# An MLP computed by seven block products with 16-bit scaled parts, in an attention and MLP kernel on one core

## The chip, the cores and the metric

The kernel runs on one core of a Trainium2 chip. The metric is the device time in microseconds. A span is the time from the first to the last instruction of the profiled execution.

## The reference

Batch 16, 256 tokens, width 512. Two attention layers, then the MLP, which the change touches:

```python
attn_out = attn_out @ out_w + out_b + residual
out = rmsnorm(attn_out, postnorm_w)            # x * rsqrt(mean(x^2) + 1e-6) * w
out = jax.nn.gelu(out @ mlp_w1 + mlp_b1) @ mlp_w2 + mlp_b2    # 512 -> 2048 -> 512
return out + residual
```

Everything is float32, for 4096 tokens in all.

## The kernel before

`build` runs two stages one behind the other, each a block of five engine programs with semaphores between them.

`stage_a` is the attention, 16 batch elements of 32 units. The order of the work is written out by hand: the table `FILL` names for each unit what is done beside the scores (projections, the first layer, loads and stores), and every engine walks through the same table in `run`. Functions `fill` of each engine do the named piece: SP's `fill` (from L463 on) issues DMAs, among them the transposes of the probabilities (L463) that TensorE's `weigh` (L661 to L665) reads; VectorE's `fill` follows behind `peak` (L889). The stage leaves its result in the DRAM scratches `mid_scratch` and `lat_scratch` and the squares' sums in `ssq`.

`stage_b` is the MLP, in 8 tiles of 512 tokens (`TILES`). Each float32 operand is the sum of a rounded part and a rest (`_hi`, `_lo`), and a product is three matmuls (`SPLIT3`). Per tile: `norm` on VectorE scales the loaded tokens, TensorE's `turn` transposes them (L1099), ScalarE and VectorE split them into `hT`. Then for each of 16 feature blocks f, `up` (L1111) makes 12 matmuls of 512 columns, ScalarE applies the GELU (L1158), VectorE's `split` makes `g_hi` and `g_lo` (L1208, L1210), and `down` (L1121) makes 12 matmuls of 512 columns into four banks that add up over f. TensorE runs `up(f)`, then `down(f - 1)`. At the end VectorE adds the residual (L1225), to which GpSimd has added the bias (L1255), and SP stores. The weights are loaded, scaled and split in eight groups during the first tile (`weights`, L1169, L1171, L1232, L1236); `w1_raw` and `w2_raw` have three buffers.

## Time and profile before

| | us |
|---|---|
| median of 3 runs | 2134.03 (2131.35 to 2138.36) |
| the profiled execution | 2126.3 |
| its span | 2124.2 |
| TensorE busy | 1922.1 (90%) |
| VectorE busy | 1096.9 (52%) |
| ScalarE busy | 955.6 (45%) |
| GpSimd busy | 919.3 (43%) |

The attention stage takes the span's first 1366 us, the MLP the other 758. In the names of the profile PE is TensorE, PEld its weight loads, DVE VectorE, ACT ScalarE, POOL GpSimd, and SPq the queue of SyncE that issues the DMAs. Buffer numbers are left out of the names, so `b_bank` is any of the MLP's eight banks. Idle time of an engine that isn't on the path to the end costs nothing; how the mean TensorE clock stands is the column PEclk (1.00 is full speed).

### The profile page before, as it was taken

What the parts mean: (1) busy time and instruction counts of PE and PEld (TensorE: products, weight loads), DVE (VectorE), ACT (ScalarE), POOL (GpSimd) and SP (SyncE); (2) the same over time, 40 slices, a digit from 0 to 9 for tenths busy, and PEclk for the clock granted to TensorE, in tenths of its full rate; (3) what the DMA queues carried; (4) which work ended last, traced back from release to release, by engine and by line L of the source; (5) the groups of instructions that cost most, each with busy time, mean ns of one, the idle gap of its engine ahead of it and who ended that gap; (6) DMA issues with size and microseconds to landing.
All of it is one profiled execution on the core that took longest, in us unless ns stands there. A gap on an engine that the chain in (4) does not pass through costs nothing. (4 is left out here: it accounts for less than half of the span.)

```text
span 2124.2 us, 41445 instructions
## 1 busy us (share of the span) xinstructions
PE 1922.1 (90%) x16012; PEld 1665.1 (78%) x16012; DVE 1096.9 (52%) x1768; ACT 955.6 (45%) x1554; POOL 919.3 (43%) x548
## 2 busy tenths in 40 slices
PE   3898898998998998998998997489999999999998
PEld 2787887887887887887887887478888888888887
DVE  3466667666666667666666665255232322223232
ACT  3466666666656666666666665242111111111111
POOL 1367667667667667667667666201110101001010
PEclk8999999999999999999999998599999999999999
DMA  3276876766666666666676666640110101101010
GB/s 114 62 138 122 151 147 128 148 138 132 145 138 126 145 144 128 145 142 128 139 148 123 144 128 126 158 156 23 40 60 0 59 0 59 55 4 59 0 40 20
DMA packets 577414, 215.81 MB, mean 102 GB/s; under 512 B 536208, under 2 KB 540752, under 8 KB 577360
## 3 DMA queue, kind: packets, MB, share of 16 engines
q1 hardware_dynamic: 577360, 215.08, 46.1%
q8 instruction: 35, 0.57, 0.1%
q14 instruction: 19, 0.16, 0.0%
HBM read 55.66 MB, written 25.17 MB: 38 GB/s over the span
## 5 line engine op out<-in xcount | busy, mean ns | idle before, releaser
L387 POOL TENSOR_TENSOR prob_s<-prob,prob_s 128x1024 f16<-128x1024 f32 x256 | 544.5, 2143 | 243.8 <-ACT prob_s L381 156.8
L767 ACT ACTIVATE prob<-bank_s,nmax 128x512 f32<-128x512 f32 x512 | 320.3, 686 | 213.7 <-DVE nmax L889 211.9
L1158 ACT ACTIVATE g<-b_bank,b1c 128x512 f32<-128x512 f32 x128 | 88.1, 688 | 609.2 <-PE b_bank L1111 609.2
L889 DVE TENSOR_REDUCE nmax<-bank_s 128x2 f32<-128x1024 f32 x256 | 306.4, 1215 | 45.4 <-PE bank_s L646 45.1
L1255 POOL TENSOR_TENSOR res<-res,b_row 128x512 f32<-128x512 f32 x32 | 46.2, 1475 | 645.4 <-DMA res<-lat_scratch 645.4
L1208 DVE CAST g_hi<-g 128x512 fp32r<-128x512 f32 x128 | 57.1, 446 | 487.3 <-ACT g L1158 487.3
L1121 PE MATMUL b_bank<-w_hi,g_hi 128*128 128x512 f32 x512 | 202.5, 395 | 0.2 <-DVE g_lo L1210 0.2
L1121 PE MATMUL b_bank<-w_hi,g_lo 128*128 128x512 f32 x512 | 202.5, 396 | 0.0
L1121 PE MATMUL b_bank<-w_lo,g_hi 128*128 128x512 f32 x512 | 202.2, 395 | 0.0
L381 ACT ACTIVATE prob_s<-prob 128x1024 f16<-128x1024 f32 x192 | 201.3, 1059 | 0.0
L665 PE MATMUL bank<-vs,pT 128*128 128x98 bf16 x1536 | 152.9, 209 | 0.0
L663 PE MATMUL bank<-vs,pT 128*128 128x66 bf16 x2048 | 147.8, 195 | 0.0
L661 PE MATMUL bank<-vs,pT 128*128 128x98 bf16 x512 | 108.9, 213 | 42.2 <-DMA pT<-prob_s 42.2
L1111 PE MATMUL b_bank<-hTn_hi,w_hi 128*128 128x512 f32 x512 | 141.3, 398 | 5.7 <-DVE hTn_lo L1199 5.7
L1111 PE MATMUL b_bank<-hTn_hi,w_lo 128*128 128x512 f32 x512 | 140.9, 397 | 0.0
L1111 PE MATMUL b_bank<-hTn_lo,w_hi 128*128 128x512 f32 x512 | 140.4, 396 | 0.0
L970 POOL TENSOR_TENSOR vs<-v_rest,one 128x512 bf16<-128x512 f32 x64 | 66.6, 1041 | 144.3 <-DVE v_rest L869 144.2
L1111 PEld LDWEIGHTS b_bank<-hTn_hi,w_hi 128*128 128x128 f32 x512 | 96.5, 189 | 29.4 <-DVE hTn_lo L1199 6.0
L1111 PEld LDWEIGHTS b_bank<-hTn_hi,w_lo 128*128 128x128 f32 x512 | 96.7, 189 | 23.5
L1111 PEld LDWEIGHTS b_bank<-hTn_lo,w_hi 128*128 128x128 f32 x512 | 96.5, 188 | 23.4
L1121 PEld LDWEIGHTS b_bank<-w_hi,g_hi 128*128 128x128 f32 x512 | 96.0, 187 | 23.7 <-DVE g_lo L1210 0.7
L1121 PEld LDWEIGHTS b_bank<-w_hi,g_lo 128*128 128x128 f32 x512 | 96.0, 187 | 23.5
(155 smaller groups left out, 4252.2 us busy)
## 6 DMA issues: line engine op xcount, KB each, us to landing
ctx_raw<-in_ctx_in SPq DMA_DIRECT2D x16, 512.0 KB, 4.6
x_raw<-in_x SPq DMA_DIRECT2D x16, 512.0 KB, 5.2
lat_scratch<-lat SPq DMA_DIRECT2D x16, 512.0 KB, 3.1
lat_b<-lat_scratch SPq DMA_DIRECT2D x16, 512.0 KB, 4.2
mid_scratch<-lat_b SPq DMA_DIRECT2D x16, 512.0 KB, 3.9
mid<-mid_scratch SPq DMA_DIRECT2D x8, 1024.0 KB, 7.8
w_raw<-in_w SPq DMA_DIRECT2D x16, 512.0 KB, 5.0
res<-lat_scratch SPq DMA_DIRECT2D x8, 1024.0 KB, 5.7
```

Source lines behind the costliest of these rows:

```text
L381: engine.activation(hi, raw, ACT.Copy).then_inc(round_a, 1)
L387: engine.tensor_tensor(prob_s[:, p % SLOTS, :, 1, :], prob[:, p % SLOTS], prob_s[:, p % SLOTS, :, 0, :], ALU.subtract).then_inc(low_at(b, ...
L661: pe.matmul(bank_o[:, o:o + VW], hi[:, 0, :], v[:, 0, :], start=True, stop=False)
L663: pe.matmul(bank_o[:, o:o + LW], lo[:, t, :], v[:, t, 0:LW], start=False, stop=False)
L665: mm = pe.matmul(bank_o[:, o:o + VW], hi[:, t, :], v[:, t, :], start=False, stop=(t == TB - 1))
L767: act.activation(prob[:, p % SLOTS, i, :], bank_s[:, u % G, :], ACT.Exp, bias=nmax[:, u:u + 1]).then_inc(s_exp, 1)
L889: dve.tensor_reduce(nmax[:, 2 * p:2 * p + 2], bank_s[:, p % 2 * 2:p % 2 * 2 + 2, :], AX.X, ALU.max, negate=True).then_inc(s_max, 1)
L970: pool.tensor_tensor(v[:, :, V0 + D:V0 + 2 * D], val, one[:, 0:1].to_broadcast([P, N]).rearrange("p (a d) -> p a d", d=D), ALU.mult).then_ ...
L1111: mm = pe.matmul(bank_d[f % 4][:, :], w1_s[wp][:, hc, f * P:(f + 1) * P], hT[mp][:, hc, :], start=(i == 0 and hc == 0), stop=(i == 2 and h ...
L1121: mm = pe.matmul(bank_o[j][:, :], g_s[gp][:, f % 2, j * P:(j + 1) * P], w2_s[wp][:, f, :], start=(f == 0 and i == 0), stop=(f == FB - 1 an ...
L1158: act.activation(g[:, f % 2, :], bank_d[f % 4][:, :], ACT.Gelu_apprx_tanh, bias=b1c[:, f:f + 1]).then_inc(gelu_done, 1)
L1208: dve.tensor_copy(g_s[0][:, f % 2, :], g[:, f % 2, :]).then_inc(g_rounded, 1)
```

## The change

Only `stage_b` is written anew; `stage_a` gets two pieces in its table.

- **Block products.** A tile is 256 tokens (16 tiles of four steps, 512 features a step). In a step both matrices are cut into 2 x 2 blocks, and their product is made from seven block products (`PRODUCTS`), with sums of blocks ahead of them and sums of the products behind. `up(t, j)` makes 84 matmuls of 128 columns, `down(t, j)` 42 of 256. TensorE runs `up(j)`, then `down` of two steps earlier.
- **16-bit parts.** Operands are scaled by powers of two and split into two float16 parts. The powers come from the weights' greatest magnitudes, which `wL` (a load of 512 KB in each batch element) and `wM` (a reduction of it on VectorE) find during `stage_a`, and from `peaks` and `levels` at the start of `stage_b`.
- **Sums of blocks.** GpSimd makes four sums of 256 columns per step for the GELU's output (`gelu_sums`), four per tile for the hidden state (`hidden_sums`), and for each of the eight weight blocks four of 512 (`weight_sums1`, `weight_sums2`). ScalarE makes the upper parts (`gelu_round`, `hidden_round`, `high`, `high_sums`), VectorE the lower ones (`gelu_rest`, `hidden_rest`, `low`).
- **Sums of products.** Each step ScalarE copies the first block product (`first_of_up`), and VectorE adds the seven in four operations (`gather`). It waits for `up_filled`, which TensorE raises at the third, fifth and seventh product. The last operation raises `u_added`, which the next `up` and the GELU wait for. `results` does the same for `down` once a tile, in step 1 of the next.
- **Transposes.** The hidden state's two parts are turned by two DMA transposes per tile (`transposes`, on SP) and no longer by TensorE.
- **First tile.** In each of its first three steps the two weight blocks of the next step are scaled, summed and split.

The diff, cut to its core. In `low` VectorE makes 1024, 512 and 2048 elements of lower parts from SBUF; `scale1`, `scale2`, `high` and `high_sums` are ScalarE activations of four times 512, 2048, 1024 + 512, and 2048 elements.

```diff
+HALF = N
+STEPS = F // HALF
+TILES = B
...
+FILL[6] = FILL[6] + ["wL"]
+FILL[10] = FILL[10] + ["wM"]
...
+                elif name == "wL":
+                    after(sp, part_read, b)
+                    if b < B // 2:
+                        sp.dma_start(w_part[:], w1[b // 2 * P:(b // 2 + 1) * P, b % 2 * 2 * N:(b % 2 + 1) * 2 * N]
+                                     ).then_inc(part_loaded, 16)
...
+                elif name == "wM":
+                    dve.wait_ge(part_loaded, b * 16 + 16)
+                    dve.tensor_reduce(wmax[:, bass.ds(b, 1)], w_part[:, :], AX.X, ALU.max,
+                                      apply_absolute_value=True).then_inc(part_read, 1)
...
+        PRODUCTS = ((6, 0, 0), (0, 1, 1), (1, 4, 4), (2, 3, 3), (3, 5, 5), (4, 6, 2), (5, 2, 6))
...
+            def load_mid(t):
+                after(sp, h_lo, t)
+                sp.dma_start(mid[:], tokens(mid_dram, t)).then_inc(mid_loaded, 16)
+            def transposes(t):
+                sp.wait_ge(h_lo, t + 1)
+                after(sp, up_filled, 3 * STEPS * (t - 1))
+                for v in range(2):
+                    sp.dma_start_transpose(hT[:, t % 2, v], h16[:, v].rearrange("p o n -> p (o n)")
+                                           ).then_inc(turned, 16)
+            def load_res(t):
+                after(sp, stored, 16 * t)
...
+            def store(t):
+                sp.wait_ge(out_ready, 3 * t + 3)
                 sp.dma_start(tokens(out, t), res[:]).then_inc(stored, 16)
...
+            load_mid(0)
...
+            weights(0)
+            weights(1)
+            transposes(0)
+            weights(2)
+            weights(3)
+            for t in range(TILES):
+                if t + 1 < TILES:
+                    load_mid(t + 1)
+                if t:
+                    store(t - 1)
+                load_res(t)
+                if t + 1 < TILES:
+                    transposes(t + 1)
+            store(TILES - 1)
...
+            def up(t, a, j):
+                if j == 0:
+                    pe.wait_ge(turned, t * 32 + 32)
+                if isinstance(t, int) and t == 0:
+                    pe.wait_ge(w1_lo, j + 1)
+                after(pe, u_added, t * (4 * STEPS) + 4 * j)
+                for pos, wo, ho in PRODUCTS:
+                    for i in range(2):
+                        for n, (wp, hp) in enumerate(SPLIT3):
+                            for c in range(2):
+                                m = c * C + i * P
+                                mm = pe.matmul(up_ps[:, pos, i * P:(i + 1) * P], w1_c[:, j, wp, wo, m:m + P],
+                                               hT[:, a, hp, 2 * ho + c, :], start=(n == 0 and c == 0),
+                                               stop=(n == 2 and c == 1))
+                    if pos == 6:
+                        mm.then_inc(up_first, 1)
+                    elif pos in (1, 3, 5):
+                        mm.then_inc(up_filled, 1)
+            def down(t, j):
+                pe.wait_ge(g_lo, t * STEPS + j + 1)
+                if isinstance(t, int) and t == 0:
+                    pe.wait_ge(w2_lo, j + 1)
+                if j == 0:
+                    after(pe, o_added, t * 4)
+                for pos, go, wo in PRODUCTS:
+                    for n, (gp, wp) in enumerate(SPLIT3):
+                        for i in range(2):
+                            mm = pe.matmul(down_ps[:, pos, :], g16[:, j % 2, gp, go, i * P:(i + 1) * P],
+                                           w2_c[:, j, wp, wo, i * C:(i + 1) * C],
+                                           start=(j == 0 and n == 0 and i == 0 and pos % 2 == 0),
+                                           stop=(j == STEPS - 1 and n == 2 and i == 1 and pos in (1, 3, 5, 6)))
+                    if pos == 6 and j == STEPS - 1:
+                        mm.then_inc(down_first, 1)
+                mm.then_inc(down_done, 1)
+            def tile(t, a, first=False):
+                for j in range(STEPS):
+                    up(t, a, j)
+                    if j >= 2:
+                        down(t, j - 2)
+                    elif not first:
+                        down(t - 1, j + 2)
...
+            def hidden_round(t):
+                act.wait_ge(normed, t * 2 + 2)
+                after(act, turned, t * 32)
+                act.activation(h16[:, 0, 0:2], mid[:, 0, :], ACT.Copy)
+                act.activation(h16[:, 0, 2], mid[:, 1, C:2 * C], ACT.Copy).then_inc(h_hi, 1)
+                act.wait_ge(t_added, t * 4 + 4)
+                act.activation(h16[:, 0, 3:7], t_sum[:], ACT.Copy).then_inc(h_hi, 1)
+            def first_of_up(t, j):
+                act.wait_ge(up_first, t * STEPS + j + 1)
+                after(act, u_added, t * (4 * STEPS) + 4 * j)
+                act.activation(first_up[:, :], up_ps[:, 6], ACT.Copy).then_inc(first_copied, 1)
...
+            def gelu(t, j):
+                act.wait_ge(u_added, t * (4 * STEPS) + 4 * j + 4)
+                after(act, g_lo, max(j - 1, 0) if isinstance(t, int) and t == 0 else t * STEPS + j - 1)
+                for r in range(2):
+                    for i in range(2):
+                        f = 4 * j + 2 * r + i
+                        ins = act.activation(g[:, j % 2, 2 * r:2 * r + 2, i * P:(i + 1) * P],
+                                             u[:, 2 * r:2 * r + 2, i * P:(i + 1) * P], ACT.Gelu_apprx_tanh,
+                                             bias=b1c[:, f:f + 1], scale=up_inv[:, 0:1])
+                ins.then_inc(gelu_done, 1)
+            def gelu_round(t, j):
+                act.wait_ge(gelu_done, t * STEPS + j + 1)
+                after(act, down_done, max(j - 1, 0) if isinstance(t, int) and t == 0 else t * STEPS + j - 1)
+                act.activation(g16[:, j % 2, 0, 0:3], g[:, j % 2, 1:4], ACT.Identity, scale=g_scale[:, 0:1]).then_inc(g_hi, 1)
+                act.wait_ge(g_added, t * (4 * STEPS) + 4 * j + 4)
+                act.activation(g16[:, j % 2, 0, 3:7], g_sum[:], ACT.Identity, scale=g_scale[:, 0:1]).then_inc(g_hi, 1)
...
+            def tile(t, first=False, more=True):
+                for j in range(STEPS):
+                    if first and j + 1 < STEPS:
+                        scale1(j + 1)
+                        high(j + 1, w1_c, blocks1, w1_scaled, w1_lo, w1_hi)
+                        scale2(j + 1)
+                        high_sums(j + 1, w1_c, w1_sum, w1_added, w1_hi)
+                    first_of_up(t, j)
+                    gelu(t, j)
+                    if j == 1 and not first:
+                        first_of_down(t - 1)
+                    gelu_round(t, j)
+                    if first and j + 1 < STEPS:
+                        high(j + 1, w2_c, blocks2, w2_scaled, w2_lo, w2_hi)
+                        high_sums(j + 1, w2_c, w2_sum, w2_added, w2_hi)
+                    if j == 1 and more:
+                        hidden_round(t + 1)
+            hidden_round(0)
...
+            def hidden_rest(t):
+                dve.wait_ge(h_hi, t * 2 + 1)
+                dve.tensor_tensor(h16[:, 1, 0:2].rearrange("p o n -> p (o n)"), mid[:, 0, :],
+                                  h16[:, 0, 0:2].rearrange("p o n -> p (o n)"), ALU.subtract)
+                dve.tensor_tensor(h16[:, 1, 2], mid[:, 1, C:2 * C], h16[:, 0, 2], ALU.subtract)
+                dve.wait_ge(h_hi, t * 2 + 2)
+                dve.tensor_tensor(h16[:, 1, 3:7], t_sum[:], h16[:, 0, 3:7], ALU.subtract).then_inc(h_lo, 1)
...
+            def gather(ps, first, added, base, filled=None):
+                if filled is not None:
+                    dve.wait_ge(up_filled, filled + 1)
+                dve.tensor_tensor(u[:, 1:5:3], both_of(first[:, :]), ps[:, 0:2], ALU.add).then_inc(added, 1)
+                dve.wait_ge(added, base + 1)
+                if filled is not None:
+                    dve.wait_ge(up_filled, filled + 2)
+                dve.tensor_tensor(u[:, 5:7], both_of(u[:, 4]), ps[:, 2:4], ALU.add).then_inc(added, 1)
+                dve.wait_ge(added, base + 2)
+                dve.tensor_tensor(u[:, 3], u[:, 6], ps[:, 2], ALU.add).then_inc(added, 1)
+                if filled is not None:
+                    dve.wait_ge(up_filled, filled + 3)
+                dve.tensor_tensor(u[:, 0:3:2], u[:, 5:7], ps[:, 4:6], ALU.add).then_inc(added, 1)
+            def up_sums(t, j):
+                dve.wait_ge(first_copied, t * STEPS + j + 1)
+                if j == 2:
+                    after(dve, out_ready, t * 3)
+                after(dve, gelu_done, t * STEPS + j)
+                gather(up_ps, first_up, u_added, t * (4 * STEPS) + 4 * j, t * (3 * STEPS) + 3 * j)
+            def gelu_rest(t, j):
+                dve.wait_ge(g_hi, t * (2 * STEPS) + 2 * j + 1)
+                dve.scalar_tensor_tensor(out=g16[:, j % 2, 1, 0:3], in0=g[:, j % 2, 1:4], scalar=g_scale[:, 0:1],
...
+                dve.wait_ge(g_hi, t * (2 * STEPS) + 2 * j + 2)
+                dve.scalar_tensor_tensor(out=g16[:, j % 2, 1, 3:7], in0=g_sum[:], scalar=g_scale[:, 0:1],
+                                         in1=g16[:, j % 2, 0, 3:7], op0=ALU.mult, op1=ALU.subtract).then_inc(g_lo, 1)
+            def results(t, gelus):
+                dve.wait_ge(down_done, t * STEPS + STEPS)
+                dve.wait_ge(o_copied, t + 1)
+                dve.wait_ge(gelu_done, gelus)
+                gather(down_ps, first_down, o_added, t * 4)
...
+            def tile(t, first=False, more=True):
+                for j in range(STEPS):
+                    if first and j + 1 < STEPS:
+                        low(j + 1, w1_c, w1_sum, blocks1, w1_hi, w1_lo)
+                    up_sums(t, j)
+                    if j:
+                        gelu_rest(t, j - 1)
+                    elif not first:
+                        gelu_rest(t - 1, STEPS - 1)
+                    if first and j + 1 < STEPS:
+                        low(j + 1, w2_c, w2_sum, blocks2, w2_hi, w2_lo)
+                    if j == 0 and more:
+                        norm(t + 1)
+                    if j == 1 and not first:
+                        results(t - 1, t * STEPS + 2)
+                    if j == 2 and more:
+                        hidden_rest(t + 1)
...
+            def gelu_sums(t, j):
+                a21, a11, a12, a22 = (g[:, j % 2, i] for i in range(4))
+                base = t * (4 * STEPS) + 4 * j
+                pool.wait_ge(gelu_done, t * STEPS + j + 1)
+                after(pool, g_lo, t * STEPS + j)
+                pool.tensor_tensor(g_sum[:, 0], a21, a22, ALU.add).then_inc(g_added, 1)
+                pool.tensor_tensor(g_sum[:, 2], a11, a21, ALU.subtract).then_inc(g_added, 1)
+                pool.wait_ge(g_added, base + 1)
+                pool.tensor_tensor(g_sum[:, 1], g_sum[:, 0], a11, ALU.subtract).then_inc(g_added, 1)
+                pool.wait_ge(g_added, base + 3)
+                pool.tensor_tensor(g_sum[:, 3], a12, g_sum[:, 1], ALU.subtract).then_inc(g_added, 1)
...
+            def tile(t, first=False, more=True):
+                for j in range(STEPS):
+                    if first and j + 1 < STEPS:
+                        weight_sums1(j + 1)
+                    gelu_sums(t, j)
+                    if first and j + 1 < STEPS:
+                        weight_sums2(j + 1)
+                    if j == 0 and more:
+                        hidden_sums(t + 1)
+                    if j == STEPS - 1:
+                        residual(t)
```

## Rows read from the trace of the kernel before

**Rows 1.** Windows: stretch, its length, busy us (instructions) per engine, PEclk, DMA share, GB/s.

```profile
100.00:1365.00 1265.00, 1129.94 (x12439) 1023.10 (x12435) 824.52 (x1319) 792.14 (x1298) 850.25 (x498) 0.96 0.68 137
...
1476.00:1567.00 91.00, 91.00 (x401) 73.47 (x399) 25.59 (x44) 12.63 (x21) 5.69 (x4) 1.00 0.10 35
```

**Rows 2.** The chain that ended last, in the MLP: start us, us, what.

```profile
1387.27 7.69 PE b_bank L1111 x24
...
1475.60 5.58 PE b_bank L1121 x24
```

**Rows 3.** Timeline of TensorE at 704 to 707: start us, us, engine, line, operation, operands.

```profile
704.84 0.29 PE L663 MATMUL bank<-vs,pT 128*128 128x66 bf16 x4
704.96 0.29 PE L665 MATMUL bank<-vs,pT 128*128 128x98 bf16 x3
...
705.14 0.28 PE L663 MATMUL bank<-vs,pT 128*128 128x66 bf16 x4
...
706.51 0.63 PE L575 MATMUL bank<-kvw_hi,hT_lo 128*128 128x256 f32 x4
706.98 0.63 PE L575 MATMUL bank<-kvw_lo,hT_hi 128*128 128x256 f32 x4
```

**Rows 4.** Groups by form on VectorE: count, busy us and mean ns, idle before.

```profile
L889 DVE TENSOR_REDUCE nmax<-bank_s 128x2 f32<-128x1024 f32 x256 | 306.4, 1215 | 45.4 <-PE bank_s L646 45.1
...
L1225 DVE TENSOR_TENSOR res<-b_bank,res 128x512 f32<-128x512 f32 x32 | 22.0, 691 | 8.2 <-PE b_bank L1121 8.0
...
L1232 DVE SCALAR_TENSOR_TENSOR w_lo<-w_raw,pw,w_hi 128x256 fp32r<-128x256 f32 x32 | 14.4, 512 | 11.4 <-ACT w_hi L1171 11.4
...
L945 DVE SCALAR_TENSOR_TENSOR qw_lo<-w_raw,qw_hi 128x2048 fp32r<-128x2048 f32 x1 | 2.3, 2293 | 1.1 <-ACT qw_hi L791 1.1
```

**Rows 5.** Groups by form on ScalarE.

```profile
L381 ACT ACTIVATE prob_s<-prob 128x1024 f16<-128x1024 f32 x192 | 201.3, 1059 | 0.0
...
L735 ACT ACTIVATE q_flat_hi<-bank,qbc 128x256 fp32r<-128x256 f32 x64 | 27.1, 481 | 26.7 <-PE bank L575 26.7
...
L791 ACT ACTIVATE qw_hi<-w_raw 128x2048 fp32r<-128x2048 f32 x1 | 1.9, 1902 | 0.0
```

**Rows 6.** GpSimd's lines L1255 and L980: duration ns min/median/max, first and last start.

```profile
L1255 POOL TENSOR_TENSOR res<-res,b_row x32: 1282/1468/2277, 1432.9 to 2044.4; 128x512 f32<-128x512 f32 x32
...
L980 POOL TENSOR_TENSOR turn_lo<-x_raw,turn_hi x16: 2346/2347/2361, 22.6 to 1200.2; 128x1024 fp32r<-128x1024 f32 x16
```

**Rows 7.** Timeline of VectorE and of GpSimd at 714.

```profile
713.91 0.69 DVE L869 TENSOR_TENSOR v_rest<-bank,vs 128x512 f32<-128x512 f32 x1 [1.88 <-ACT vs L744]
...
714.68 1.04 POOL L970 TENSOR_TENSOR vs<-v_rest,one 128x512 bf16<-128x512 f32 x1 [3.21 <-DVE v_rest L869]
```

**Rows 8.** Timeline of both, 1431 to 1440, and two undisturbed VectorE operations (1383, 1560).

```profile
1383.60 1.22 DVE L1236 TENSOR_TENSOR w_lo<-w_raw,w_hi 128x1024 fp32r<-128x1024 f32 x1
...
1432.93 6.45 POOL L1255 TENSOR_TENSOR res<-res,b_row 128x512 f32<-128x512 f32 x4 [78.87 <-DMA res<-lat_scratch]
...
1434.49 2.30 DVE L1236 TENSOR_TENSOR w_lo<-w_raw,w_hi 128x1024 fp32r<-128x1024 f32 x1
1436.72 1.51 DVE L1208 CAST g_hi<-g 128x512 fp32r<-128x512 f32 x1
...
1560.43 0.43 DVE L1208 CAST g_hi<-g 128x512 fp32r<-128x512 f32 x1 [4.45 <-ACT g L1158]
```

**Rows 9.** DMA: SP's time to issue (ns min/median/max); issues with KB and us to landing.

```profile
L463 SPq DMA_TRANSPOSE pT<-prob_s x256: 1317/2013/4772, 94.5 to 1345.0; - x128
...
pT<-prob_s SPq DMA_TRANSPOSE x256, 4.5
```

**Rows 10.** Waits of TensorE in the attention stage: us in total, times, longest us.

```profile
PE bank L661 <- DMA pT<-prob_s: 42.2, 33, 4.1
```

**Rows 11.** Timeline: the first instruction of the MLP stage on ScalarE, SP's last.

```profile
1367.70 1.28 ACT L1146 ACT_TABLE_LOAD   x1 [2.46 <-PEq L209]
...
2119.50 0.39 SPq L1069 DMA_DIRECT2D result<-res  x1
```

## What the change should do to the time

> **What bounds the kernel now.** I read the windows first. In the attention stage (100 to 1365 us) TensorE is busy for 1129.9 of 1265 us, and no other engine for more than 850; in the MLP one tile of 512 tokens is a window of 91 us in which TensorE is busy for all 91, VectorE for 25.6, ScalarE for 12.6 and GpSimd for 5.7 [rows 1]. The chain of waits then says the same of the MLP: it is nothing but TensorE, 24 matmuls of 512 columns in 5.58 us, 233 ns each [rows 2]. So in the MLP only fewer or cheaper matmuls help, and every other engine has room to spare. The stage begins at 1367.7 and its first matmul at 1387.3 [rows 2, 11]. After the last sum the store is issued at 2119.5 and the span ends at 2124.2, 4.7 us later [rows 11].
>
> **TensorE's part of the change.** A step is a quarter of the features for 256 tokens, so there are 64. Before, 512 tokens took 384 matmuls of 512 columns (89.4 us) plus the transposes, 91 us, or 45.5 us per 256 tokens [rows 1, 2]. After, a step has 7 x 2 x 3 x 2 = 84 matmuls of 128 columns (up) and 7 x 3 x 2 = 42 of 256 (down), each with its own weight load. Nearest are the attention's products, also 16-bit with a 128x128 load for every matmul: eight (four of 66 and four of 98 columns, 656 in all) start every 0.30 us, the 66s about 30 ns apart and the 98s 44, so 0.43 ns a column and little else [rows 3]. That gives 57 ns for 128 columns and 112 for 256: up 4.8 us, down 4.7, a step of **9.5 us**, a tile of 38.0. The lower end is 2.4 GHz and 3 ns a matmul (9.3 a step); the upper is the 32-bit rows' 0.47 us for four of 256, 118 ns (9.9) [rows 3]. The transposes leave TensorE for the DMA queue.
>
> The Trainium skill, TensorE: Matmul & The Clock Gate, section Back-to-back issue gap, speaks against this change: it gives about 81 ns per matmul where every matmul of 128 columns has its load. By it, up would be 6.8 us and a tile 46. The row has shorter matmuls, with a load each, at 37 ns; I go by the row, and keep that case below.
>
> **The other engines form a ring.** This is the term that decides. gelu_sums(j) on GpSimd waits for g_lo of j-1 (g_sum has one buffer); gelu_rest(j-1), which gives it, stands on VectorE behind up_sums(j), which waits for first_of_up(j) on ScalarE, and that stands behind gelu_round(j-1), which waits for gelu_sums(j-1). TensorE isn't in this ring. Once round:
> - G, the gather: 512 elements from PSUM 0.69 us twice, each waited for (0.06), 256 in 0.35, 512 in 0.69 [rows 4]: 2.5.
> - R, gelu_rest: 768 and 1024 elements with both inputs in SBUF; 1024 take 1.2 alone [rows 4, 8]: 0.8 + 1.2 = 2.0.
> - P, gelu_sums: four of 256 elements. GpSimd has 1282 ns at least for 512 and 2347 for 1024, so 2.08 ns an element and 0.22 us besides [rows 6]: 0.75 each, 3.05 with a wait. The row is of 512, so I bound it: 0.55 if nothing is fixed (2.3), 0.95 if it shares (3.8).
> - A, the second round, 1024 with a scale: 1.04; F, the copy of 256: 0.4 [rows 5].
> - three hand-overs of 0.08 to 0.1 (VectorE ends at 714.60, GpSimd starts at 714.68) [rows 7]: 0.3.
> Sum **9.3 us**, as good as TensorE's own 9.5.
>
> Some of a tile's extra work lies on the ring. hidden_round(t+1) stands on ScalarE between gelu_round(1) and first_of_up(2), with 512, 256 and 1024 elements: 0.48 + 0.27 + 0.95 = 1.7 [rows 5]. norm(t+1) and hidden_rest(t+1) start on VectorE just as gelu_sums of steps 0 and 2 starts. The two engines get in each other's way: beside GpSimd a VectorE operation of 1024 took 2.30 us, not 1.22, a cast of 512 1.51, not 0.43, and the four GpSimd sums 6.45 us, not 4 x 1.28 = 5.1 [rows 4, 6, 8]. VectorE ran for about 2.5 us in that time, and GpSimd lost 1.3, so I charge GpSimd with half of VectorE's work: norm (two of 512, each like the cast's 0.43 [rows 8], of which 0.3 works) 0.3, hidden_rest (0.53 + 0.27 + 1.07 = 1.9) 1.0. results(t-1) starts two us after a gather and is through 4.2 us later, before the ring comes back to VectorE: nothing, as long as down(3) is done. A tile by the ring is 4 x 9.3 + 1.7 + 1.3 = **40.2 us**; TensorE waits 2.2 us in it.
>
> The Trainium skill, SBUF — State Buffer, section Who interferes with whom, has VectorE operations with two SBUF inputs and GpSimd reads exclude each other, the second one blocked until the first ends. VectorE's rows agree; GpSimd's loss of 1.3 us for 2.5 is only half of that. By the rule the ring would be 41.3.
>
> **The transposes.** h_lo is written by hidden_rest(t+1), 2.0 + 3.3 us after the gather of step 2; then SP issues two DMA transposes of 7/8 of the attention's size. One takes 4.5 us to land and SP 2.0 to issue [rows 9]: together 6.0 (issued behind one another) to 8.4 (run singly); I take 7.2. From one tile's first product to the next: 5.75 + 9.7 + 11.0 + 5.3 + 7.2 = 39.0 us. This isn't later than the ring, but only just. The loads of `mid` and of the residual have a tile's time.
>
> **The first tile.** It prepares the weights as it goes, one block for each step, and nearly in series: gelu_sums (5.1 from the gather) -> weight_sums2, 4 x 1.28 (+0.9 beside VectorE's low) = 6.0 -> rounding 2048 elements, 1.9 -> scale1, 1.6 -> weight_sums1, 6.0 -> 1.9 -> low 2.3 -> gather 2.5, with waits 27.7 [rows 4 to 6, 8]. The first time hidden_sums(1) waits for norm(1), behind low: 31.3; the second time hidden_round lies in it: 29.4; then 25.1 to the landed transposes of tile 1. Before the first gather: raw weights at 1378, the chain of the first block to 1390, the second block's to 1408. So tile 1's first product starts at 1408 + 31.3 + 29.4 + 25.1 = 1494. A tile took 127 us of which only 40 are its own. Before, this cost 20.
>
> **The attention stage** gets 16 loads of 512 KB and 16 reductions of 1024 elements (1.2 us [rows 4]). SP's issue of the load stands ahead of a transpose, and the reduction ahead of VectorE's later peaks. TensorE waited for transposes only 42 us in all [rows 10], and stage and VectorE have room. Bounds: -5 (the order shifts luckily) to 16 x (1.2 + 1.4) = 42. I take 10, near the low end, since TensorE's row is at 89%.
>
> **The sum.** 1494, and 6 to the first gather, 3 more for a clock that fell to its 1.2 GHz level in TensorE's waiting (the start of the stage before shows that level too: 24 matmuls in 7.69 us, not 5.6 [rows 2]): 1503. 15 tiles x 40.2 = 603, less the last one's ring and its extras (12.3): 2093 for the last gather. Then R, P, A, 1.2, the last down 4.7, its gather 2.6, 1.6, the store 4.7: 21. 2114 + 10 = 2124 of span, the same as 2124.2. The profiled run took 2126.3, the median is 2134.0, 7.7 above; the same offsets give **2134 us**.
>
> **Rivals.**
> - Ring cheaper: 256 elements on GpSimd in 0.55 us, so the ring is 8.5 and the transposes or TensorE (38.0 to 39.0) bound a tile; 15 x 1.7 = 26 less, with a free attention stage 36: about 2103. For it: small operations were never seen on GpSimd. Against it: two sizes there agree on a fixed part.
> - Ring longer, slower than before: GpSimd's 256 elements at 0.95, or full exclusion. The ring has 9.7 to 10.1 in place of 9.3, a tile 42.2: 2134 + 30 = 2164. It decides from 40.4 us a tile on. For it: GpSimd's median for 512 is 1468, not 1282 [rows 6], and each hand-over counts 60 times.
> - Transposes run singly and beside the residual load, 9.5 us: a tile 41.3, 2150.
> - The attention stage pays in full: 2166.
> - A matmul of 128 columns with its load takes 81 ns: 15 x 6 us on top: 2220.
>
> **How the numbers follow.** Chances: forecast 0.40 (its own range 2118 to 2150), ring cheaper 0.28, ring longer 0.15, transposes 0.07, attention 0.07, dear matmuls 0.03. 0.3% is 6.4 us, about what a measurement can tell here. Of the forecast's 0.40, 0.12 fall below 2127.6, 0.17 within, 0.11 above 2140.4. So faster 0.40, same 0.18, slower 0.42. The range reaches into both sides: 2096 to 2170.
>
> **What would show it.** Right: TensorE's columns at 57 ns, its busy share of an MLP tile near 94%; a tile of 256 tokens at 40.2; TensorE waiting mostly for VectorE's u at a step's start; GpSimd's 256-element sums at 0.75 us; tile 1's first product 127 us after the stage's start; attention longer by 10. Wrong: a tile at 38 with no waits (ring off the path), waits for DMA hT at a tile's start (transposes), GpSimd's sums outside 0.6 to 0.85, or a first tile outside 110 to 145.

## The result and the profile after

The changed kernel takes 2155.07 us (median of 4 runs, 2151.82 to 2161.84), the kernel before 2133.84 beside it: ratio 1.011, interval 1.0089 to 1.0131. It is slower by 1.1%. The time lies in the predicted range, but the forecast was no change. Runs taken at different times have their own runs of the kernel before beside them, and their ratios go by those. The profiled execution took 2151.82 us.

The page of the changed kernel: span, busy times, and the shares of the whole span that the chain that ended last spends on each engine.

```profile
span 2150.0 us, 52815 instructions
...
PE 1811.1 (84%) x20879; PEld 1654.3 (77%) x20879; DVE 1359.4 (63%) x2008; ACT 1191.4 (55%) x1910; POOL 1213.8 (56%) x900
...
DVE 11%; POOL 9%; issue 8%; ACT 5%; DMA 1%; PE 1%; DVEq 0%; ACTq 0%; SPq 0%; POOLq 0%
```

TensorE is busy for 111 us less than before and the time is longer. In the MLP the chain was nothing but TensorE [rows 2]; now the chain, which reaches back over about the MLP stage (35% of the span), has TensorE for 1% of the span, and VectorE, GpSimd and ScalarE for 25%. The windows say where (columns as in [rows 1]):

```profile
100.00:1365.00 1265.00, 1133.69 (x12383) 1025.85 (x12383) 842.42 (x1330) 789.32 (x1292) 847.64 (x498) 0.95 0.68 143
1380.00:1520.00 140.00, 37.74 (x423) 35.63 (x423) 73.23 (x73) 67.22 (x80) 65.11 (x53) 0.62 0.29 86
1520.00:2100.00 580.00, 534.52 (x7177) 500.91 (x7178) 373.09 (x509) 277.20 (x452) 260.93 (x314) 1.00 0.26 62
```

Up to 1365 us the attention stage's busy times are within some 2% of those before [rows 1], though the MLP stage starts at 1379.4 in this profile and not at 1367.7. The first tile fills 140 us, in which no engine is busy for more than 73. Behind it TensorE is at 92%. Before, a tile of 512 tokens had it at 100% [rows 1].

One tile in the timeline of the changed kernel (TensorE, VectorE, GpSimd, ScalarE, SP; start us, us, engine, line, operation, in brackets the idle time before and what ended it):

```profile
1643.02 4.86 PE L1177 MATMUL up_ps<-hTc,w_c 128*128 128x128 f16 x84 [3.08 <-DMA hTc<-h]
1647.72 4.75 PE L1194 MATMUL down_ps<-w_c,g 128*128 128x256 f16 x42
1652.31 4.85 PE L1177 MATMUL up_ps<-hTc,w_c 128*128 128x128 f16 x84
...
1671.42 4.86 PE L1177 MATMUL up_ps<-hTc,w_c 128*128 128x128 f16 x84 [0.40 <-DVE u L1403]
...
1682.91 4.86 PE L1177 MATMUL up_ps<-hTc,w_c 128*128 128x128 f16 x84 [2.04 <-DMA hTc<-h]
...
1642.06 1.28 DVE L1417 SCALAR_TENSOR_TENSOR g<-g_sum,g_scale,g 128x1024 f16<-128x1024 f32 x1
1647.97 0.69 DVE L1394 TENSOR_TENSOR u<-first_up,up_ps 128x512 f32<-128x512 f32 x1 [4.63 <-PE up_ps L1177]
...
1649.84 0.68 DVE L1403 TENSOR_TENSOR u<-u,up_ps 128x512 f32<-128x512 f32 x1
...
1673.40 0.69 DVE L1371 TENSOR_TENSOR h<-mid,h 128x512 f16<-128x512 f32 x1
1674.01 0.95 DVE L1373 TENSOR_TENSOR h<-mid,h 128x256 f16<-128x256 f32 x1
1674.88 1.75 DVE L1375 TENSOR_TENSOR h<-t_sum,h 128x1024 f16<-128x1024 f32 x1
...
1643.48 0.73 POOL L1515 TENSOR_TENSOR g_sum<-g 128x256 f32<-128x256 f32 x1 [6.40 <-DVE g L1417]
...
1645.66 0.72 POOL L1520 TENSOR_TENSOR g_sum<-g,g_sum 128x256 f32<-128x256 f32 x1
...
1673.63 1.04 POOL L1515 TENSOR_TENSOR g_sum<-g 128x256 f32<-128x256 f32 x1 [8.33 <-DVE g L1417]
1674.64 0.90 POOL L1516 TENSOR_TENSOR g_sum<-g 128x256 f32<-128x256 f32 x1
1675.51 1.70 POOL L1518 TENSOR_TENSOR g_sum<-g_sum,g 128x256 f32<-128x256 f32 x1
1677.29 0.73 POOL L1520 TENSOR_TENSOR g_sum<-g,g_sum 128x256 f32<-128x256 f32 x1
...
1646.41 1.15 ACT L1263 ACTIVATE g<-g_sum,g_scale 128x1024 f16<-128x1024 f32 x1 [2.12 <-POOL g_sum L1520]
1647.47 0.36 ACT L1240 ACTIVATE first_up<-up_ps 128x256 f32<-128x256 f32 x1
...
1635.73 3.72 SPq L1134 DMA_TRANSPOSE hTc<-h  x2
...
1676.66 3.67 SPq L1134 DMA_TRANSPOSE hTc<-h  x2
```

A tile takes 40.9 us (the transposes are issued every 40.92 us, from 1594.83 to 2044.89). A step of TensorE alone is 1652.31 - 1643.02 = 9.29, so four are 37.1. Once round the ring, in its order: GpSimd's four sums, ScalarE's rounding, the copy of the first product, VectorE's gather, its rest. The gather starts at 1647.97, 0.1 us after up's last matmul has ended (1647.88), so the sums that may begin at the third product begin behind the seventh. The trace puts this one wait down to TensorE, whose end and the copy's (1647.83) are 0.05 us apart; for the next three gathers (1657.57, 1668.81, 1679.59) it names the copy. So it is the copy that the sums wait for, and the copy stands behind the rounding.

TensorE's own list of waits from 1500 to 2150 (us in total, times, longest) names something else:

```profile
PE up_ps L1177 <- DMA hTc<-h: 46.0, 15, 12.2
PE up_ps L1177 <- DVE u L1403: 10.8, 12, 1.4
PE down_ps L1194 <- DVE g L1417: 2.9, 2, 2.5
```

Which of the two sets the tile is what the first runs ask.

### The profile page after: what moved, and what is told of

It reads as the page before. It is cut to its first block and busy times, and to the rows that moved or that the text cites. A ratio compares the mean times of both kernels' runs of the same rounds, so it can differ in the third digit from the quotient of the medians.

```text
span 2150.0 us, 52815 instructions
## 1 busy us (share of the span) xinstructions
PE 1811.1 (84%) x20879; PEld 1654.3 (77%) x20879; DVE 1359.4 (63%) x2008; ACT 1191.4 (55%) x1910; POOL 1213.8 (56%) x900
## 5 line engine op out<-in xcount | busy, mean ns | idle before, releaser
L1177 PE MATMUL up_ps<-hTc,w_c 128*128 128x128 f16 x5376 | 321.1, 223 | 139.1 <-DVE u L1403 75.4
L1177 PEld LDWEIGHTS up_ps<-hTc,w_c 128*128 128x128 f16 x5376 | 313.3, 100 | 148.2 <-issue 104.7
L1194 PE MATMUL down_ps<-w_c,g 128*128 128x256 f16 x2688 | 305.5, 273 | 2.9 <-DVE g L1417 2.9
L1194 PEld LDWEIGHTS down_ps<-w_c,g 128*128 128x128 f16 x2688 | 261.0, 98 | 33.2 <-DVE g L1417 3.5
L1515 POOL TENSOR_TENSOR g_sum<-g 128x256 f32<-128x256 f32 x64 | 52.5, 821 | 371.6 <-DVE g L1417 315.3
L1253 ACT ACTIVATE g<-u,b1c,up_inv 128x256 f32<-128x256 f32 x256 | 132.8, 589 | 184.4 <-DVE u L1403 184.4
L1263 ACT ACTIVATE g<-g_sum,g_scale 128x1024 f16<-128x1024 f32 x64 | 73.5, 1149 | 155.0 <-POOL g_sum L1520 155.0
L674 PE MATMUL bank<-vs,pT 128*128 128x98 bf16 x512 | 109.2, 213 | 42.6 <-DMA pT<-prob_s 42.5
L674 PEld LDWEIGHTS bank<-vs,pT 128*128 128x128 f16 x512 | 50.4, 99 | 80.6 <-issue 41.8
L676 PEld LDWEIGHTS bank<-vs,pT 128*128 128x128 f16 x2048 | 106.8, 99 | 0.1
L1002 POOL TENSOR_TENSOR p<-p,rec 128x512 f32<-128x512 f32 x64 | 73.0, 1141 | 52.4 <-DVE rec L859 52.4
L877 DVE SCALAR_TENSOR_TENSOR k_flat_lo<-bank,kbc,k_flat_hi 128x512 fp32r<-128x512 f32 x64 | 48.1, 751 | 67.8 <-ACT k_flat_hi L753 67.8
L678 PEld LDWEIGHTS bank<-vs,pT 128*128 128x128 f16 x1536 | 89.9, 99 | 0.0
```

The costliest lines, as they stand in the source:

```text
L674: pe.matmul(bank_o[:, o:o + VW], hi[:, 0, :], v[:, 0, :], start=True, stop=False)
L676: pe.matmul(bank_o[:, o:o + LW], lo[:, t, :], v[:, t, 0:LW], start=False, stop=False)
L678: mm = pe.matmul(bank_o[:, o:o + VW], hi[:, t, :], v[:, t, :], start=False, stop=(t == TB - 1))
L1177: mm = pe.matmul(up_ps[:, pos, i * P:(i + 1) * P], w1_c[:, j, wp, wo, m:m + P], hT[:, a, hp, 2 * ho + c, :], start=(n == 0 and c == 0), st ...
L1194: mm = pe.matmul(down_ps[:, pos, :], g16[:, j % 2, gp, go, i * P:(i + 1) * P], w2_c[:, j, wp, wo, i * C:(i + 1) * C], start=(j == 0 and n ...
L1253: ins = act.activation(g[:, j % 2, 2 * r:2 * r + 2, i * P:(i + 1) * P], u[:, 2 * r:2 * r + 2, i * P:(i + 1) * P], ACT.Gelu_apprx_tanh, bia ...
```

## The experiments

Theory R: the ring sets the tile, and the waits for the transposes are its slack, come due at the one place where TensorE also waits for something else. Theory T: the path over hidden_rest and the transposes sets it. Theory L: the rest of the loss is the first tile.

The MLP stage starts between 1376.0 and 1387.7 us in the profiles of kernels with the new attention stage, a scatter larger than most effects looked for. So beside each median here is the MLP stage alone in that run's one profile, from its first instruction to the end of the span:

| kernel | MLP stage, us |
|---|---|
| before; changed | 756.5; 770.6 |
| runs 1 to 6 | 770.6; 774.2; 744.9; 793.2; 777.4; 764.6 |
| run 7 (kernel before with the scan) | 756.1 |
| runs 8 to 12 | 723.4; 741.6; 710.5; 767.8; 736.7 |

**1. One transpose.** From the third tile on only the upper part is turned; the lower part's turned copy stays that of the first two tiles, so a part of the product is of old values.

```diff
-                for v in range(2):
+                for v in range(2 if t < 2 else 1):
...
-                    pe.wait_ge(turned, t * 32 + 32)
+                    pe.wait_ge(turned, 32 if isinstance(t, int) and t == 0 else t * 16 + 48)
...
```

> Edit of the changed kernel: from the third tile on only the upper part of the hidden state is transposed (the lower part's turned copy stays that of the first two tiles, so that part of the product is of old values). Ring theory: TensorE's wait for the transposes (46 us in all, 2 to 3 us a tile) goes, but the ring's period of 40.9 us a tile stays, and TensorE waits for u instead: time 2150 to 2157. Rival (the transposes bound the tile): 14 tiles x 2.4 us = 34 us less, 2121.

Measured 2151.44 us (two runs), ratio 1.0098 [1.0067, 1.0129]. TensorE's waits from 1535 on:

```profile
PE up_ps L1177 <- DVE u L1403: 30.5, 20, 2.3
PE down_ps L1194 <- DVE g L1417: 3.8, 2, 2.5
...
```

The waits for the transposes are gone, and a tile is 40.9 us as before, the MLP stage 770.6 as before. R, not T: the name in the list of waits was the last to come, not the cause.

**2. Sums at the seventh product.** Every operation of the gather waits for all seven.

```diff
-                    dve.wait_ge(up_filled, filled + 1)
+                    dve.wait_ge(up_filled, filled + 3)
...
-                    dve.wait_ge(up_filled, filled + 2)
+                    dve.wait_ge(up_filled, filled + 3)
```

> Edit of the changed kernel: VectorE's gather of up waits for the seventh product before its first operation, in place of the third, fifth and seventh. Ring theory: in the trace a gather starts 0.1 to 3.3 us after the step's last matmul anyway (1647.97 against 1647.9, 1657.57 against 1657.2, 1668.81 against 1666.4, 1679.59 against 1676.3), since the copy of the first product comes late; so the early start hides nothing: tile 40.9 to 41.1, time 2155 to 2158. Rival (the early start carries the step): each gather is 1.7 us later, 4 x 1.7 a tile, 100 us more, 2255.

Measured 2158.59 us, 1.0135 [1.011, 1.016], a tile 41.0. The medians are 3.5 us apart and the MLP stages 3.6; the intervals overlap. So the early start is worth about 4 us, not the 100 of the rival: in this kernel it hardly happens.

**3. The ring cut.** ScalarE's round of the block sums (wait for `g_added`, 1024 elements) is moved behind first_of_up of the next step.

```diff
                     first_of_up(t, j)
+                    if j:
+                        round_sums(t, j - 1)
+                    elif not first:
+                        round_sums(t - 1, STEPS - 1)
                     gelu(t, j)
```

> Edit of the changed kernel: ScalarE rounds the GELU's block sums of step j-1 (1024 elements) behind its copy of step j's first product, no longer ahead of it. Nothing else. Theory (a ring of GpSimd sums, ScalarE round, ScalarE copy, VectorE gather and VectorE rest sets the tile at 40.9 us, TensorE's own work is 37.1): the ring is cut, because the copy no longer waits for GpSimd. A tile falls to 37.1 to 37.8 us, TensorE's waits for u vanish, the wait for the transposes is under 0.7 us a tile; 15 tiles x 3.3 = 50 us less, so a time near 2105 and a ratio to the kernel before of 0.985 to 0.99. Rival (the transposes that TensorE is seen waiting for, 2 to 3 us a tile, are the bound themselves): hidden_rest isn't earlier by more than the ring's 0.6 us, so the tile stays above 40.2 and the time above 2144. Rival (matmuls are dearer in the full stream than they look): the tile stays at 40.9.

Measured 2124.91 us, 0.997 [0.9953, 0.9987]: 30 us less by one order of two instructions, 26 of them in the MLP stage of the two profiles. That is what R says. The tile is 39.1 in the mean, not 37.5: it alternates between 37.8 and 40.2. Its waits from 1535 on:

```profile
PE up_ps L1177 <- issue: 16.9, 6, 2.9
PE up_ps L1177 <- DMA hTc<-h: 5.2, 8, 0.9
```

With the ring gone, T has its turn, and at every second tile TensorE is idle and waits for nothing that the trace names.

**4. hidden_rest behind GpSimd's sums**, so that the two don't meet.

```diff
                     if j == 2 and more:
+                        dve.wait_ge(g_added, t * (4 * STEPS) + 12)
                         hidden_rest(t + 1)
```

> Edit of the changed kernel: in step 2 VectorE waits for GpSimd's four sums before it starts hidden_rest, so that the two no longer run beside each other. Theory (they hold each other up: GpSimd's sums of step 2 take 4.4 us in place of 2.9, and they are on the ring): the ring shrinks by 1.5 us a tile to 39.4, but h_lo comes 2 us later, and the path over the transposes then takes 40.3: a tile of 40.3 and 9 us less, 2146; each GpSimd sum of step 2 at 0.73 us. Rival (a late h_lo is all that counts): tile 41.5 to 43, 2165 or more.

Measured 2171.02 us, 1.0177 [1.0157, 1.0196]. The expectation failed and its rival came out: GpSimd's sums take 0.73 us each, as it said, and h_lo comes 2.1 us later behind the gather of step 2, but a tile is 42.6 us in the mean: 2 us is more than the transposes' path had left. From its timeline of TensorE:

```profile
1643.02 7.25 PE L1177 MATMUL up_ps<-hTc,w_c 128*128 128x128 f16 x84 [3.99 <-DMA hTc<-h]
```

After a wait of 3.99 us the 84 matmuls take 7.25, not 4.86: the clock had fallen (0.68 granted in the mean from 1643 to 1651, where the changed kernel has 1.00). It is down at the start of every tile here, after the waits of 2.3 to 2.8 us too (6.49), so beside the later h_lo the first 84 matmuls of a tile are some 2 us longer in the mean. T was closer behind R than the expectation had it. The changed kernel's timeline shows how close: at 1647.9 up's end and the copy's end are within 0.1 us of each other.

**5. hidden_rest ahead of gelu_rest** in step 2.

```diff
                     up_sums(t, j)
+                    if j == 2 and more and not first:
+                        hidden_rest(t + 1)
                     if j:
                         gelu_rest(t, j - 1)
...
-                    if j == 2 and more:
+                    if j == 2 and more and first:
                         hidden_rest(t + 1)
```

> Edit of the changed kernel: in step 2, from the second tile on, VectorE makes hidden_rest ahead of gelu_rest(1), not behind it. The transposes start 3 us earlier. Ring theory: gelu_rest, which is on the ring, comes 2.2 us later, and the 1.5 us lost beside GpSimd are saved: tile 40.9 + 0.7 = 41.6, 15 x 0.7 = 10 us more, 2165, and TensorE's wait for the transposes is gone all the same. Rival (transposes bound the tile): 2 to 3 us a tile less, 2115.

Measured 2156.78 us, 1.0104 [1.0079, 1.0128]. No wait for the transposes is left, GpSimd's sums start later (10.4 us idle before those of step 2, 8.3 before) but take 0.73 each, and a tile is 41.5. The path that TensorE waits for became shorter by 3 us and nothing was gained: R again. The tile has the price that was expected (41.6), and the MLP stage is 6.8 us longer; the medians show less of it (1.7 us, with a spread of 11). At the end of each pair of tiles TensorE is now idle for 3.2 to 3.8 us with no name (20.4 us in 6 times); the tile is 41.5 there and within a pair.

**6. mid's load ahead of the weights** in SP's queue.

```diff
             transposes(0)
+            load_mid(1)
             weights(2)
             weights(3)
             for t in range(TILES):
-                if t + 1 < TILES:
+                if 0 < t and t + 1 < TILES:
                     load_mid(t + 1)
```

> Edit of the changed kernel: SP issues the load of mid for tile 1 ahead of the weight loads of steps 2 and 3, on which it waited (issued at 1443.9 us, VectorE waited 7.1 us for it at 1450.2, and GpSimd's hidden_sums and weight_sums1 behind it). Theory: the first tile is 7.1 us shorter (step 0 to step 1 32 us between the gathers, not 39.2), the rest as it was: time 2148. Rival (that wait was hidden by VectorE's and GpSimd's weight work): no change, 2155.

Measured 2151.56 us (2139.54 to 2154.31), 1.0074 [1.004, 1.0108]. In the changed kernel (SP, then VectorE):

```profile
1443.12 0.37 SPq L1123 DMA_DIRECT2D w_odd<-in_w  x1
1443.86 0.37 SPq L1128 DMA_DIRECT2D mid<-mid_scratch  x1
...
1450.17 0.88 DVE L1335 TENSOR_SCALAR mid<-mid,rms 128x512 f32<-128x512 f32 x2 [7.08 <-DMA mid<-mid_scratch]
```

The load of `mid` stood behind a weight load (L1123) that waited until w2_lo of two blocks earlier was made, since it overwrites that buffer, and VectorE waited 7.08 us for it. With the edit it is issued at 1405.07, and from the stage's first load to tile 1's first product it is 1385.21 to 1519.29, 134.1 us against 1379.40 to 1520.90, 141.5: 7.4 less, of which 7.2 lie between the gathers of steps 0 and 1 (31.9 us for 39.2). The medians differ by 3.5 only, with a spread of 15 us; by the ratios, 1.0074 for 1.011, it is 7.7. Theory L holds for that part of the first tile; the rest of its excess was read from the trace and not tried.

**7. The scan alone**, in the kernel before: only `wL` and `wM`.

> The kernel before, with only the 16 loads of 512 KB and the 16 reductions that the change puts into the attention stage (their result isn't used). Theory: the attention stage's end moved from 1365 to about 1377 us in the changed kernel's profile because of them; 5 to 12 us more, 2137 to 2143. Rival (the move was scatter of that one execution, for its like with one load moved in the MLP stage began 6 us later still): no change within 3 us.

Measured 2139.26 us, 1.0018 [1.0005, 1.0031] against the kernel before: 3.9 us, by the interval 1 to 7. Single profiles can't tell it: in this run's the MLP stage starts at 1382.8, 15 us later than in the profile before.

**8. Four edits together**: 3, 5 and 6, and the residual's load behind the transposes.

```diff
-                load_res(t)
                 if t + 1 < TILES:
                     transposes(t + 1)
+                load_res(t)
```

> The changed kernel with four edits: the late round that cut the ring (run late_round), mid for tile 1 loaded early (run mid_first), hidden_rest ahead of gelu_rest(1), and SP's load of the residual behind the transposes. Theory: with the ring cut the tile was 37.8 and 40.2 in turn, bound by the path over the transposes: results (4.3 us into step 2), gather (6.9), gelu_rest, hidden_rest beside GpSimd (12.2), transposes of 7.4 to 9.3 us beside the residual load. hidden_rest first takes 3 us off it, the load moved 1 to 2.5. TensorE's own 37.1 us a tile is then all that is left: tile 37.1 to 37.5; against late_round 15 x 1.8 = 27 us less and 7 in the first tile: 2091, ratio 0.98. Rival (a gap of another cause holds late_round's tile at 39.1): 2118.

Measured 2103.15 us, 0.9846 [0.9827, 0.9866], faster than both kernels, and 12 us slower than expected. A tile is 37.1 or 39.1 us, in turn; TensorE's program is a loop over pairs of tiles, and the longer one ends a pair. From its timeline, the first product after a pair, and its waits from 1535 on:

```profile
1715.14 4.86 PE L1178 MATMUL up_ps<-hTc,w_c 128*128 128x128 f16 x84 [1.86 <-issue]
...
PE up_ps L1178 <- issue: 11.3, 6, 2.2
```

**9. Three edits**: 8 without 5.

> The four edits without the one that puts hidden_rest ahead of gelu_rest in step 2. With ScalarE's order changed alone a tile took 39.1 us in the mean, alternating 37.8 and 40.2, and the path over the transposes set it. With the residual's load behind the transposes they should land 0.6 to 0.9 us sooner, but hidden_rest stands behind gelu_rest for its 2.2 us again. Theory: a tile of 38.3 to 38.6 against 37.9 to 38.1, so 7 to 10 us more than with four edits: 2110, with waits for the transposes at every second tile. Rival: the transposes' load order was the whole of it and hidden_rest's place is worth nothing: 2103. The other rival: the load order is worth nothing: 39.1 a tile, 2118.

Measured 2120.5 us, 0.9946 [0.9928, 0.9965]. hidden_rest's place gained nothing with the ring, and is worth 17 us without it (18 in the MLP stages). I had expected 7 to 10. TensorE's waits are those of run 3 (16.9 us without a name, 5.3 for the transposes), and against run 3 the MLP stage is 3.3 us shorter, less than the 6.0 that the early load of `mid` gave alone: so the residual's load behind the transposes is worth nothing by itself, as the second rival had it.

**10. TensorE's loop written out**, on top of the four edits.

```diff
-            with pe.Fori(1, TILES // 2) as r:
+            for r in range(1, TILES // 2):
```

> The four edits together, and TensorE's loop over pairs of tiles written out, so that its program has no branch back; nothing else is changed. With the four edits a tile takes 37.1 us and every second one 1.9 more, at the end of a pair, where TensorE is idle for 1.8 us and waits for nothing that the trace names (11.3 us in 6 spells). Theory: that is the loop's end on TensorE's own sequencer. Then every tile takes 37.1, and 7 x 1.9 = 13 us go from 2103: about 2090. Rival: the path over hidden_rest and the transposes comes out at one tile in two (the spell falls at a tile's first product): then the idle stays, under the name of a wait for the transposes, and the time is 2103. A second rival: the program written out is seven times as long and must be fetched, and costs more than the branch: over 2105.

Measured **2089.61 us** (2087.72 to 2091.72), 0.9808 [0.9778, 0.9837]. The window of two tiles, 74.20 us, has TensorE busy for all of it:

```profile
1642.00:1716.20 74.20, 74.20 (x1011) 70.31 (x1009) 51.25 (x73) 39.08 (x65) 33.64 (x44) 1.00 0.26 69
```

The idle time without a name was the end of TensorE's loop. Against run 8 the medians are 13.5 us apart and the MLP stages 12.9; the ratios, which go by other runs of the kernel before, say 8, and their intervals overlap by a hair. The traces decide it: six idle times of 1.8 to 2.2 us are gone.

**11. The loop written out in the changed kernel**, and nothing else.

> The changed kernel with TensorE's loop over pairs of tiles written out, and nothing else. With the four edits this gave 13.5 us (2103.15 to 2089.61). Theory: in the changed kernel the ring of VectorE, GpSimd and ScalarE sets the tile, TensorE isn't in it, and the loop's end lies in its idle time: a tile stays at 40.9 us, the time at 2155, within 0.3%; only TensorE's waits get shorter (46.0 us for the transposes, 3.1 at the end of a pair and 2.0 within one). Rival: the loop's end was a part of the surprise, since it delays the first product of every second tile: then up to 7 x 1.9 = 13 us are gained, 2142.

Measured 2148.99 us (2145.71 to 2157.96), 1.0079 [1.0048, 1.011]. A tile stays at 40.93 us; the waits for the transposes fall from 33.8 to 26.5 us, those for u rise from 10.8 to 16.4. The interval overlaps that of the changed kernel, so the 6 us between the medians aren't settled; the tile didn't get them.

**12. Sums at the seventh, with the four edits.**

> The four edits together, but VectorE waits for the seventh product before its first sum, as in the run with the sums at the seventh alone, where the ring set the tile. With the four edits TensorE sets it, and VectorE is early: it starts at the third product and waits 0.37, 0.65 and 0.20 us for the next ones, its gather ends 0.8 us after up's last matmul. Started at the seventh, the gather ends 2.6 us after it, 1.8 us later. Theory: down (4.6 us on TensorE) covers that, so nothing is lost while TensorE sets the pace: 2103, within 0.3%. Rival: the ring through VectorE, GpSimd and ScalarE is within 1.8 us of TensorE's step, or the path of the transposes is: then up to 1.8 us in each of 64 steps, at least one in each tile: 2115 to 2200.

Measured 2116.26 us, 0.9943 [0.9912, 0.9974]. Within a pair a tile is 37.1 us still, since down covers the later gather. At a pair's end:

```profile
1706.18 6.49 PE L1178 MATMUL up_ps<-hTc,w_c 128*128 128x128 f16 x84 [2.52 <-issue]
```

The idle time is 2.52, not 1.86 us, and the clock is down after it (0.75 granted from 1706.2 to 1713), so 84 matmuls take 6.49. Such a tile is 40.9 us in the mean instead of 39.1; six of them are 11 of the 13 us lost. Theory and rival were each half right: nothing is lost within a pair, and some 2 us at its end. Why the loop's end takes longer there wasn't tried.

## Why the prediction was wrong

What bounds the tiles, and by what, was right; the ring was in it, with its place and nearly its size. The forecast of no change was a sum of 9.6 us less in the MLP (746.9 for 756.5) and 10 more for attention. The MLP came out 14.1 longer instead, and more than half of the 23.7 us between forecast and measured MLP is the first tile's term. By its own steps:

- **TensorE's part**: right. Up 4.69 us from start to start, 56 ns a matmul, down 4.59, 109 ns; a step 9.28 (9.5 forecast, 9.3 to 9.9). The Trainium skill's 81 ns per matmul with its own load (TensorE: Matmul & The Clock Gate, Back-to-back issue gap) isn't borne out.
- **The ring** (G gather, R gelu_rest, P GpSimd's sums, A the second round, F the copy): G 2.55 (2.5), R 2.13 (2.0), P 2.9 (3.05), A 1.05 (1.04), F 0.36 (0.4): 9.3 from gather to gather with nothing else on it, as forecast. A tile was **40.9** for 40.2. Most of the extra is hidden_rest beside GpSimd's sums: 4.4 us for 2.9, so 1.5 where I had charged 1.0. From the first gather of tile 1 to the last one it took 598.4 us for 590.7, 7.7 more.
- **The transposes**: from issue to first product 6.3 us within a pair of tiles (1676.66 to 1682.91) and 7.3 at its end (7.2 forecast), the path close behind the ring, as said. But one of its signs misleads: TensorE was to wait mostly for u, and waits for the transposes were to mean that they set the tile. It waited 33.8 us for the transposes and 10.8 for u, and the ring set the tile all the same (run 1).
- **The first tile: the step that failed.** 127 us forecast, 141.5 measured. It counted the engines and not SP's queue, and said that the load of `mid` has a tile's time: load_mid(1) stands behind weights(3), and from the first gather to the second it took 7.9 us more than forecast (run 6 gives back 7.4). To the end of the first gather it took 48.4 us, not 40.3. From the timeline:

```profile
1387.51 0.17 DVE L1341 TENSOR_TENSOR w_peak<-wmax,pw 128x8 f32<-128x8 f32 x1 [6.20 <-DMA b_row<-in_b]
1389.60 0.56 DVE L1354 TENSOR_REDUCE level<-up_ps 128x3 f32<-128x384 f32 x1
...
1393.48 2.55 ACT L1270 ACTIVATE w_c<-w_c,pws 128x512 f32<-128x512 f32 x4
...
1404.44 2.62 DVE L1384 TENSOR_TENSOR w_c<-w_sum,w_c 128x2048 f16<-128x2048 f32 x1 [3.10 <-ACT w_c L1288]
1406.98 2.28 DVE L1380 TENSOR_TENSOR w_c<-w_c 128x1024 f16<-128x1024 f32 x1
...
1404.88 3.31 POOL L1505 TENSOR_TENSOR w_sum<-w_c,w_sum 128x512 f32<-128x512 f32 x1
```

  VectorE waits 6.20 us for the bias row ahead of peaks and of norm(0), and levels' small operations take from 1389.60 to 1392.99. So ScalarE starts to scale the first block 14.1 us after the stage's start, not 10.3, and the first block is done at 27.7, not 22.3; weight sums beside `low` take up to 3.31 us, where 1.27 is the undisturbed time. `low` is through at 46.1, not 40.3, and only then comes the first gather itself, 2.4 us: the sum had counted on from the gather's end and left it out. These parts are read from one trace; no run tried them.
- **The attention stage**: mis-sized the other way, 3.9 us for 10 (run 7). This was luck for the number: it hid some 6 us of what the MLP lost.
- **The sum.** Without the 10 us for attention the forecast's span ends at 2114.6, so the MLP was to take 2114.6 - 1367.7 = 746.9 us. It took 2150.0 - 1379.4 = 770.6, or 23.7 more: 14.0 up to the first gather of tile 1, 7.7 in 15 tiles, 2.1 at the end, where the last rest meets the residual. Before, it took 2124.2 - 1367.7 = 756.5. So the MLP lost 14.1 us and the scan 3.9; of the 21.2 between the medians 3 stay open, within what the scan's interval leaves.

Of the rivals, "ring longer" named the side, but not its condition (GpSimd's sums took 0.73 us each, not 0.95) and too large a price (42.2 a tile). The first tile was none of the rivals, and that was the gap: its 127 us rested on the longest sum of unseen pieces and entered the total without bounds. Among the signs it was allowed 110 to 145, and 141.5 is inside: a width of 35 us where 6.4 decide. Two small sums are off besides: the cheaper ring with a free attention stage gives 2098, not 2103, and 6.4 us over 15 tiles decide from 40.6, not 40.4.

## What to carry to other kernels

Fewer matmuls moved the bound into a ring across three engines in which TensorE has no part; walk each ring through the queues, once round, before counting what the busiest engine saves, and then look for two instructions of one queue whose order closes it: one such swap gave 30 us (26 in the MLP stage). In a list of waits the name is that of the last to come; shorten that one alone and see whether the period changes, before believing it. A prologue in series needs bounds of its own, with every queue that feeds it, SP's first.

## What the runs showed that I hadn't expected

- The end of TensorE's loop left TensorE idle for 1.8 to 2.2 us once it had no other idle time, 2 of 39.1 us in every second tile; written out, the loop has none of it (12.9 us between the MLP stages of runs 8 and 10). Where TensorE waits anyway, a tile didn't change (run 11).
- TensorE's clock: from the third tile on the changed kernel's 84 matmuls of up took 4.86 us after idle times of up to 3.23 us; after 3.99 us in run 4 7.25, but after 2.28 there 6.49. In run 12 they took 6.49 after 2.17 us (at 1627.67) and 4.86 after 2.16 (at 1941.02). The length of the wait alone doesn't tell whether the clock falls.
- GpSimd lost 1.5 us beside 2.2 us of VectorE's work (its length in run 5, where they don't meet), and VectorE 1.1: GpSimd's four sums took 1.04, 0.90, 1.70 and 0.73 us for 0.73 each, hidden_rest's three operations 0.69, 0.95 and 1.75 for 0.69, 0.42 and 1.22. Both lose, and GpSimd more than the half that I took.
